# Cross-attention operands in two float32r parts, head pairs in 64-row tiles, and two-bank max slots

### Which function is being tuned?

```python
x = x + _L0_xattn_ref(_layernorm(x), ctx, ctx, Wq, bq, Wk, bk, Wv, bv, Wo, bo)
x = x + _L0_ffn_ref(_layernorm(x), ...)      # causal self-attention, then an 8-expert top-2 FFN

def _L0_xattn_ref(q, k, v, ...):             # q: 1024 x 128, k = v = ctx: 6404 x 128
    qh, kh, vh = split(q @ Wq + bq), split(k @ Wk + bk), split(v @ Wv + bv)   # 16 heads of 8
    attn = softmax(einsum('bhqd,bhkd->bhqk', qh, kh) / sqrt(8))
    out = einsum('bhqk,bhkd->bqhd', attn, vh)
    return out.reshape(1, 1024, 128) @ Wo + bo
```

### What does the change do?

- Queries and keys are split in two parts of type float32r (4 bytes) instead of three of bfloat16. 4 products x 8 dimensions make 32 rows, 35 with the maxima. The max pass uses the 35 rows too, with zeros in the last three.
- Two heads of a group lie at rows 0 and 64 of the array, and a matmul names its tile by `tile_position`. A max slot is two PSUM banks, one for each head of a pair, filled by two matmuls ("hi" at row 64, "lo" at row 0) of 128 x 512 and reduced by one VectorE instruction of 128 x 2 x 512. There are 2 such slots instead of 4 of one bank; a unit has 104 of them, 8 narrower (2 x 260).
- Keys go to DRAM and come back chunk by chunk (512 keys), and the max pass of unit 0 is woven with the projections of keys and values. The value bias is added at the end to the output instead of to each value. Values are read from `V` directly, without a copy on GpSimd.
- The last 4 keys of a unit are 2 matmuls of 128 rows from a staging tile `TK`.
- All loops of cross-attention are unrolled from one list of items, which TensorE, ScalarE and VectorE all follow.

```diff
+PAIRS = HG // 2
+SPLIT = 2
+TERMS = SPLIT * SPLIT * HD
+MROWS = 3
+ROWS = TERMS + MROWS
...
+KRING = 6
...
-SLOTS = 4
+SLOTS = 2
...
+def order1():
+    items = [("ln", 0), ("nx", 0), ("k", 0), ("xt", 0), ("k", 1), ("q", 0), ("k", 2), ("k", 3)]
+    halves = {1: ("ln", 1), 2: ("nx", 1), 3: ("xt", 1), 4: ("q", 1)}
+    slot = lambda u, i, x: [(w, u, i) + divmod(x, PAIRS) for w in ("hi", "lo")]
+    for c in range(CHUNKS):
+        for x in range(QB * PAIRS):
+            items += slot(0, c, x)
+            if x == 1 and c + 4 < CHUNKS:
+                items.append(("k", c + 4))
+            if x == 3 and c in halves:
+                items.append(halves[c])
+            if x == 5:
+                items.append(("v", c))
+    items += [("parts", 0), ("vt", 0)]
+    side = [(u, i, x) for u in range(1, UNITS) for i in range(CHUNKS) for x in range(QB * PAIRS)]
+    held = []
+    def take(weight):
+        got = []
+        while side and weight > 0:
+            u, i, x = side.pop(0)
+            got += slot(u, i, x)
+            weight -= 1 if i < CHUNKS - 1 else 0.5
+            if (i, x) == (CHUNKS - 1, QB * PAIRS - 1):
+                got.append(("parts", u))
+                if u == UNITS - 1:
+                    held.append(("rows", u))
+            if (i, x) == (0, 2):
+                held.append(("rows", u - 1))
+        return got
+    items += take(3) + [held.pop()] + take(2 * LAG - 3)
+    for u in range(UNITS):
+        for kt in range(KT):
+            a, b = take(1), take(1)
+            items += [("score", u, kt, 0)] + a[:1] + [("score", u, kt, 1)] + a[1:]
+            items += [("score", u, kt, 2)] + b
+            items += held
+            held.clear()
+            if kt or u:
+                items.append(("values", u, kt - 1) if kt else ("values", u - 1, KT - 1))
+            if u and kt == 0:
+                items.append(("end", u - 1))
+            items.append(("score", u, kt, 3))
+            if kt == 0:
+                items.append(("tail", u))
+            if u and kt == 1:
+                held.append(("out", u - 1))
...
+    return items + [("values", UNITS - 1, KT - 1), ("end", UNITS - 1), ("out", UNITS - 1)]
...
-        kparts = nc.dram_tensor("kparts", [PARTS, P, SKP], BF16, kind="Internal").ap()
-        qparts = nc.dram_tensor("qparts", [PARTS, P, N], BF16, kind="Internal").ap()
+        way0 = 2 * (output_use(UNITS - 2) % SLOTS)
+        WAY = [[1, 3, way0], [1, 3, 3]]
+        kparts = nc.dram_tensor("kparts", [SPLIT, P, SK], F32, kind="Internal").ap()
+        qparts = nc.dram_tensor("qparts", [SPLIT, P, N], F32, kind="Internal").ap()
...
+        keys = shared(("KS0", [P, PAIRS, SK], F32R), ("KS1", [P, PAIRS, SK], F32R))
+        _, ctxT, K3 = shared(("KS0_below", [P, PAIRS, SK], F32R), ("ctxT", [P, SK], F32),
+                             ("K3", [P, KRING, SPLIT, CW], F32R))
+        assert SK + KRING * SPLIT * CW <= PAIRS * SK
...
-        QU = sb("QU", [P, 3, HG, QH], BF16)
+        [QU] = shared(("QU", [P, 3, PAIRS, QH], F32R))
+        QUf = sb("QUf", [P, 3 * PAIRS * QH * 2], BF16)
+        TK = sb("TK", [P, NG, PAIRS, P], F32R)
...
-                src = qparts[:, :, half * QH:(half + 1) * QH].rearrange("j (h d) n -> j d h n", d=HD)
-                for j in range(PARTS):
-                    for i in range(PARTS):
-                        r = (PARTS * j + i) * HD
-                        put(QU[r:r + HD, u % 3, :, :], src[i, :, g * HG:(g + 1) * HG, :], qu_in[u % 3])
-            def stage_keys(g, parts=range(PARTS)):
-                src = kparts.rearrange("j (h d) n -> j d h n", d=HD)
-                for j in parts:
-                    for i in range(PARTS):
-                        r = (PARTS * j + i) * HD
-                        put(keys[g % 2][r:r + HD, :, :], src[j, :, g * HG:(g + 1) * HG, :], keys_in[g % 2])
-            for c in range(CHUNKS):
-                sp.wait_ge(S["k_p3"], c + 1)
+                for i in range(SPLIT):
+                    src = qparts[i, g * HG * HD:(g + 1) * HG * HD, half * QH:(half + 1) * QH]\
+                        .rearrange("(t r d) n -> r d t n", t=PAIRS, d=HD)
+                    for j in range(SPLIT):
+                        for r in range(2):
+                            row = 64 * r + (SPLIT * j + i) * HD
+                            put(QU[row:row + HD, u % 3, :, :].bitcast(F32), src[r], qu_in[u % 3])
+            def stage_keys(g, a, w, s):
+                for j in range(SPLIT):
+                    src = kparts[j, g * HG * HD:(g + 1) * HG * HD, a:a + w]\
+                        .rearrange("(t r d) n -> r d t n", t=PAIRS, d=HD)
+                    for i in range(SPLIT):
+                        for r in range(2):
+                            row = 64 * r + (SPLIT * j + i) * HD
+                            put(keys[g % 2][row:row + HD, :, a:a + w].bitcast(F32), src[r], s)
...
+            def store_keys(c):
+                sp.wait_ge(S["k_l"], c + 1)
                 a, w = c * CW, cwidth(c)
-                put(kparts[:, :, a:a + w].rearrange("j p n -> p j n"), K3[:, c % KRING, :, 0:w], kstored[c % KRING])
...
+            def first_stage(c):
+                sp.wait_ge(kstored[c % KRING], 16 * (c // KRING + 1))
+                stage_keys(0, c * CW, cwidth(c), first_keys[c])
+            def store_queries(half):
+                sp.wait_ge(S["q_l"], half + 1)
+                q = slice(half * QH, (half + 1) * QH)
+                put(qparts[:, :, q].rearrange("j p n -> p j n"), q3[:, :, q].bitcast(F32), S["q3stored"])
+                sp.wait_ge(S["q3stored"], 16 * (half + 1))
+            store_keys(0)
+            first_stage(0)
+            store_queries(0)
             stage_queries(0)
...
+            for c in range(1, CHUNKS):
+                store_keys(c)
+                if c >= 2:
+                    first_stage(c - 1)
+                if c == 7:
+                    store_queries(1)
+                    stage_queries(1)
+                    stage_queries(2)
+            first_stage(CHUNKS - 1)
+            sp.wait_ge(S["ones_set"], 5 + 2 * HG)
+            stage_tail()
...
+            pool.memset(QU[32:64, :, :, :].bitcast(F32), 0.0).then_inc(S["ones_set"], 1)
+            pool.memset(QU[96:128, :, :, :].bitcast(F32), 0.0).then_inc(S["ones_set"], 1)
+            for c in range(CHUNKS):
+                for r in range(2):
+                    pool.memset(keys[0][64 * r + TERMS:64 * r + ROWS, :, c * CW:c * CW + cwidth(c)].bitcast(F32), 1.0)\
+                        .then_inc(S["key_ones"], 1)
+            pool.wait_ge(S["key_ones"], 2 * CHUNKS)
...
-            def stage(u, kt, slot):
-                if u or not (isinstance(kt, int) and kt < STEP):
-                    pool.wait_ge(S["av_done"], APU * u + kt - 1)
-                g = u // NHALF
-                pool.tensor_copy(VST[:, slot, :, 0:VC], V[:, bass.ds(kt, 1), g * HG:(g + 1) * HG, :]
-                                 .rearrange("k a h c -> k (a h) c")).then_inc(S["vst_ready"], 1)
-            for u in range(UNITS):
-                stage(u, 0, 0)
-                stage(u, 1, 1)
-                with pool.Fori(0, TURNS) as i:
-                    for j in range(STEP):
-                        stage(u, i * STEP + (j + 2), (j + 2) % STEP)
...
+            for item in ITEMS1:
+                what, u = item[:2]
+                if what == "ln":
+                    ln_sqrt(u + 1, half_blocks[u])
+                if what == "k":
+                    c, w = u, cwidth(u)
                     act.wait_ge(S["k_proj"], c + 1)
                     if c >= KRING:
                         act.wait_ge(kstored[c % KRING], 16 * (c // KRING))
-                    act.activation(K3[:, c % KRING, 0, 0:w], ps[:, score_bank(c), 0:w], ACT.Identity,
-                                   bias=cols[:, 1:2]).then_inc(S["k_p1"], 1)
...
+                    act.activation(K3[:, c % KRING, 0, 0:w], ps[:, proj_bank(item), 0:w], ACT.Identity,
+                                   bias=cols[:, 1:2]).then_inc(S["k_h"], 1)
+                if what == "q":
+                    q = slice(u * QH, (u + 1) * QH)
+                    act.wait_ge(S["q_f32"], u + 1)
+                    act.activation(q3[:, 0, q], qf[:, q], ACT.Copy).then_inc(S["q_h"], 1)
...
+                if what == "rows":
+                    n = USE1[item]
+                    act.wait_ge(S["p1_ready"], n + 1)
+                    act.activation(QU[TERMS:ROWS, u % 3, :, :], ps[TERMS:ROWS, 2 * (n % 2):2 * (n % 2) + 2, :], ACT.Copy)\
                        .then_inc(S["shift_rows"], 1)
...
+                if what == "score":
+                    kt, h = item[2:]
+                    k = APU * u + kt
+                    if h == 0 and KT * u + kt >= STEP:
+                        back = KT * u + kt - STEP
+                        act.wait_ge(S["av_done"], APU * (back // KT) + back % KT + 1)
+                    n = SPU * u + (h if kt == 0 else 1 + HG * kt + h)
```

(204 more changed lines are left out.)

500 lines of the change are left out of this document (160 added, 340 removed).

### Where does the old version spend its time?

How to read it: one execution, slowest core, us unless ns; L and a number is a source line. 1 busy time by engine, 2 the same in 40 slices (tenths; PEclk the granted TensorE clock), 3 DMA queues, 4 the chain that set the end, 5 groups by cost and what they waited for, 6 DMA issues and landing times.

```text
span 1743.2 us, 37404 instructions
## 1 busy us (share of the span) xinstructions
PE 1602.3 (92%) x8918; PEld 557.8 (32%) x8918; DVE 1328.1 (76%) x2812; ACT 1028.2 (59%) x1982; POOL 91.0 (5%) x411
## 2 busy tenths in 40 slices
PE   7069999999999999999999999999999968888899
PEld 4012223333333333333333333333322234332333
DVE  7069989999999999999999999999942076781533
ACT  4000047767776776777777677767788925457433
POOL 0000000000000000000000000000001000000000
PEclk9555579999999999999999999999999977799999
DMA  8555100000003300000420000000001325000000
GB/s 235 73 123 59 21 1 0 0 7 0 0 0 51 42 0 8 0 0 0 60 32 0 7 0 0 10 10 0 0 1 31 55 43 134 1 1 1 0 0 12
DMA packets 26280, 44.32 MB, mean 25 GB/s; under 512 B 3468, under 2 KB 22644, under 8 KB 24588
## 3 DMA queue, kind: packets, MB, share of 16 engines
q1 hardware_dynamic: 26236, 43.76, 13.9%
HBM read 35.95 MB, written 7.82 MB: 25 GB/s over the span
## 4 chain that ended last, share of the span: by engine, by line
PE 79%; DVE 8%; ACT 6%; DMA 4%; issue 3%; ACTq 0%; SPq 0%; DVEq 0%
PE ps L1089 26%; PE ps L1114 20%; PE ps L1103 18%; ACT PR L583 3%; PE ps L1409 3%; PE ps L1378 3%; DMA QU<-qparts 2%; DVE C L1005 2%; DVE PM L829 2%; PE ps L1335 2%; PE ps L1367 2%; PE ps L1354 1%; DMA qparts<-PR 1%; ACT KS L672 1%; PE ps L1125 0%
## 5 line engine op out<-in xcount | busy, mean ns | idle before, releaser
L829 DVE TENSOR_REDUCE PM<-ps 128x388 f32 (+1 forms) x2176 | 1055.0, 552 | 146.5 <-PE ps L1089 138.3
L583 ACT ACTIVATE PR<-ps 128x512 f32<-128x512 f32 (+2 forms) x1792 | 905.9, 591 | 352.3 <-PE ps L1103 293.5
L1089 PE MATMUL ps<-KS,QU 72*128 (+1 forms) x2176 | 726.6, 353 | 60.4 <-DMA QU<-qparts 55.8
L1103 PE MATMUL ps<-QU,KS 99*128 99x512 bf16 x1600 | 586.6, 383 | 9.1 <-ACT PR L583 8.3
L1114 PE MATMUL ps<-PR,VST 128*32 128x512 f32 x3200 | 428.6, 608 | 4.2 <-ACT PR L583 4.2
L1089 PEld LDWEIGHTS ps<-KS,QU 72*128 72x128 bf16 x2176 | 211.8, 98 | 562.6 <-DVE PM L829 271.2
L1103 PEld LDWEIGHTS ps<-QU,KS 99*128 (+1 forms) x1600 | 152.7, 98 | 236.0 <-issue 116.6
L536 POOL COPY VST<-V 128x36 f32 (+1 forms) x400 | 88.1, 220 | 1294.7 <-PE ps L1114 1238.0
L599 ACT ACTIVATE QU<-ps 3x512 bf16<-3x512 f32 x16 | 9.4, 586 | 212.1 <-PE ps L1125 211.9
L1005 DVE TENSOR_REDUCE C<-ps 128x1 f32<-128x128 f32 (+7 forms) x128 | 91.8, 752 | 32.7 <-PE ps L1337 31.6
L1114 PEld LDWEIGHTS ps<-PR,VST 128*32 128x32 f32 x3200 | 63.1, 108 | 118.9 <-issue 95.9
(11 more groups left out here) (147 smaller groups left out, 480.7 us busy)
## 6 DMA issues: line engine op xcount, KB each, us to landing
KS<-kparts SPq DMA_DIRECT2D x36, 402.0 KB
kparts<-KS SPq DMA_DIRECT2D x12, 384.0 KB, 3.1
KS<-in_ctxT SPq DMA_DIRECT2D x12, 256.0 KB, 5.1
KS<-in_padrows SPq DMA_DIRECT2D x2, 1356.8 KB
QU<-qparts SPq DMA_DIRECT2D x72, 32.0 KB
KS<-q2parts SPq DMA_DIRECT2D x18, 128.0 KB
KS<-k2parts SPq DMA_DIRECT2D x18, 128.0 KB
KS<-in_fc1T SPq DMA_DIRECT2D x1, 2048.0 KB, 18.3
```

What stands on the lines that cost most here:

```text
L583: act.activation(dst, src, ACT.Exp).then_inc(S["exp_done"], 1)
L829: dve.tensor_reduce(PM[:, h, qb, at], ps[:, bank, 0:MW], AX.X, ALU.max).then_inc(S["p1_free"], 1)
L1089: pe.matmul(ps[:, bank, 0:MW], QU[0:PROD, u % 3, h, qb * P:(qb + 1) * P], keys[(u // NHALF) % 2][0:PROD, h, bass.ds(k0, MW)], start=True, ...
L1103: pe.matmul(ps[:, bank, :], keys[(u // NHALF) % 2][0:ROWS2, h, bass.ds(kt * P, P)], QU[0:ROWS2, u % 3, h, :], start=True, stop=True).then_ ...
```

### How fast was the old version?

| | |
|---|---|
| Time, median of 3 runs | 1739.59 us (1738.56 to 1742.61) |
| Span of the profiled execution | 1743.2 us |
| PE (TensorE) busy | 1602.3 us, 92%, 8918 matmul records |
| DVE (VectorE) busy | 1328.1 us, 76% |
| ACT (ScalarE) busy | 1028.2 us, 59% |
| POOL (GpSimd) busy | 91.0 us, 5% |
| Mean granted TensorE clock | 0.922 of full speed |
| HBM read, written | 35.95 MB, 7.82 MB |

### Faster or slower?

Change in run time: +9.3%.

The changed kernel takes 1941.6 us (median of 4 executions, 1890.6 to 1970.3) where the kernel before takes 1741.1 us: the ratio is 1.0926, 95% interval 1.0844 to 1.1007, slower. The spread is part of the result. Executions differ in how much of them is spent at full TensorE clock: mean clocks of 0.815, 0.801, 0.766 and 0.765 go with 1890.6, 1913.3, 1970.3 and 1969.9 us. The ratio counts the two with the higher clocks. The execution profiled is the one of 1969.9 us (span 1968.0, mean clock 0.765).

What follows compares the result with a forecast made beforehand. The prediction took TensorE and VectorE to bound the steady part together, with VectorE setting the pace after the change. Steady units, start and last pass gave 1740 - 133 - 65 - 5 = 1537 us; predicted 1535 us, 8 in 10 between 1455 and 1630.

Steps and rivals of the forecast that it cites:

- 19 us in each of seven passes: Steady score passes: each unit falls from about 147 us to about 128 us, 7 x 19 = 133 us saved.
- a milder risk is that a less busy TensorE loses clock: TensorE's clock: named as a risk milder than the strongest rival, with no size or chance of its own.
- Float32r and the row tiles: TensorE's scores and max tiles: float32r streams as bfloat16, pairs at rows 0 and 64 overlap, so they halve.
- The strongest rival: TensorE: float32r takes several passes, row tiles don't overlap; 200 us or more per unit, near 2150 us; slower overall 0.08.
- VectorE's need per unit: VectorE in a steady unit: reductions save about 16 us; with maxima, rows and output it needs near 118 us.
- The 128 us for a pass at full clock: Steady unit: VectorE sets the pace at near 118 us; with some 8% lost to handovers, about 128 us.
- The start: First max pass, woven by chunk: starts near 25 us, VectorE-bound with some 15 us of splits beside it; 65 us saved.
- the prediction's own marks, 235 and 165 us: End of the first max pass: about 235 us before the change, near 165 us after it.
- The last pass: Last score pass: stays on ScalarE and "loses a few us" of its time, entered as -5 in the sum.

### Why was the prediction wrong?

The prediction was 1535 us (1455 to 1630), faster with a chance of 0.91. Measured: 1941.6 us against 1741.1. Two steps failed: the clock, which cost about 190 us and turned a kernel as fast as before into a slower one, and the time of a score pass at full clock, where the prediction saved 19 us in each of seven passes and the runs show 2.6 (146.2 instead of 148.8 us).

**The main cause: with 35 rows instead of 72 and 99 in use, the products no longer keep TensorE's clock at full.** For stretches of whole score passes the granted clock is 0.50, the lower of its two levels (1.2 instead of 2.4 GHz). A pass then takes 222 us instead of 147. In the profiled execution three of the eight passes are so, and lose 78, 77 and 83 us against the kernel before; the total difference is 225 us. With 64 rows in each half of the array, 29 of them ones against zeros, and everything else the same, the kernel took 1749.4 us. With another order of the score tiles the pair of runs was 2145.7 us (35 rows) and 1704.5 us (64 rows). Neither the columns of the value matmuls (32 instead of 9: 1905 to 2331 us; 9 instead of 32 in the kernel before: 1736.4 us) nor the short waits in each step (fewer of them: 2145.7 us) brought it about.

The rows don't settle the clock by themselves. With 35 rows the same instructions also ran whole passes at full clock in the same execution, and which passes did so changed from one execution to the next. What moves the clock from one level to the other, and whether the type float32r has a part in it, was not tested.

The first step that failed is the one that took full clock for granted: "a milder risk is that a less busy TensorE loses clock" had no term in the sum, and by its wording it needed an engine with more idle time. TensorE was not less busy. From 800 to 950 us in the changed kernel it is busy all the time at half clock:

```profile
800.00:950.00 150.00, 149.98 (x546) 49.51 (x539) 78.85 (x69) 68.78 (x133) 0.00 (x0) 0.50 0.00 1
```

The kernel before had a hint, though a weak one. Its first max pass, with only the 72-row products, ran at 0.50 from start to end although TensorE showed as busy 38.7 of 40 us. Those records overlap: by an estimate, the 86 tiles of 388 columns are 27.8 us of streaming at 1.2 GHz, so the array didn't stream all the time.

The Trainium skill, in "TensorE: Matmul & The Clock Gate", section "What's actually happening", says that the clock depends on how busy TensorE has been recently. The traces don't agree with this if busy means the busy time of the profile: the clock was 0.50 with 35 rows and TensorE busy 149.98 of 150 us, and 1.00 with 64 rows and TensorE busy 182.95 of 200 us.

**Float32r and the row tiles: right.** The prediction took float32r to stream like bfloat16 and two tiles at rows 0 and 64 to overlap. Two stretches at half clock, with one slot (two matmuls) and two slots (four) filled:

```profile
34.96 0.79 PE L1052 MATMUL ps<-KS,QU 35*128 35x512 f32 x2 [1.55 <-DVE PM L892]
...
139.36 1.22 PE L1052 MATMUL ps<-KS,QU 35*128 35x512 f32 x4
```

The second pair adds 0.43 us, which is 512 columns at 1.2 GHz: one pass, two matmuls at once. The strongest rival that the prediction named, several passes and no overlap, had its time near 2150 us. The 1941.6 us measured are not a part of that: the slow stretches are slow by the clock.

**VectorE's need per unit: right.** Forecast 118 us, measured 120 to 122 us busy (two reductions of 1,024 columns in 2.36 us). But the prediction had VectorE set the pace, and it doesn't: at full clock it makes 2.9% of the chain of waits.

**The 128 us for a pass at full clock: too low, the second step that failed.** The prediction took VectorE's 118 us, added 8% for handovers, and so saved 7 x 19 = 133 us. Measured were 146 us for a pass at full clock, where the kernel before took 148.8. So the kernel with 64 rows, with its clock back, still took 1749.4 us and not 1535. TensorE's own part fell to some 2.2 us of a 2.81 us step (half of the 4.45 us that a step takes at half clock, where TensorE never waits). But the order of the list gave the saving back: a score tile behind the value matmuls meets banks that ScalarE hasn't emptied (0.66 us of waiting in a step), and ScalarE then starves during the value matmuls. The fourth score tile put ahead of the value matmuls, with 64 rows, brought a pass to 138.8 us. That accounts for 7 us; the last 11 us to 128 were not pursued (VectorE still waits 0.29 us in a step of 2.65).

**The start: 65 us forecast, 17 measured** (first score tile at 214.6 instead of 231.6 us; the prediction's own marks, 235 and 165 us, lie 70 apart and not 65). The max pass did start early, at 29 us, but its reductions lasted until 186 us, not 165: 10.5 us for a chunk of which 9.1 are reductions, and waits for the keys' parts and the projections at half clock. Then 21 us more went in a place that the prediction did not look at:

```profile
186.13 21.58 POOL L589 MEMSET KS<- 3x12808 f32 x2 [150.88 <-PE ps L1189]
...
187.07 9.87 DVE L781 CAST C<-C 128x16 bf16<-128x16 f32 x1
...
196.97 0.17 DVE L782 TENSOR_TENSOR C<-C 128x16 f32<-128x16 f32 x1
197.18 10.58 DVE L781 CAST C<-C 128x16 bf16<-128x16 f32 x1
207.78 0.18 DVE L782 TENSOR_TENSOR C<-C 128x16 f32<-128x16 f32 x1
```

The two casts of 16 columns take 0.18 us elsewhere. Here each lasts until one of GpSimd's two fills of the rows of ones (21.58 us together) is over, and the first score pass waits for them. The Trainium skill, in "SBUF — State Buffer", section "SBUF: two separate sides", says that VectorE in a two-port mode and GpSimd lock a shared pair of ports for a whole instruction, and the other blocks. The trace agrees: each cast ends with a fill, and the subtraction between them takes 0.17 us. That the casts ran in such a mode is taken from this match; no row names the mode.

**The last pass: a few us of gain forecast, 83 us lost.** It has scores and values only, and the clock was 0.59 on average from 1410 to 1620 us. This part came back only partly with 64 rows: 152.7 us against 115.8 before. The clock still fell to half there, from the start of the pass to 1260 us and from 1287 to 1317 us. A second difference is in the code: the kernel before used a fourth bank for score tiles in its last pass, and the changed kernel has three. At full clock a step of that pass takes 2.59 us against 1.97, with ScalarE idle for 0.52 us of it, where ScalarE had no gap before. That the bank makes the difference, and how the 37 us divide, was not tested. This part is why a kernel whose middle passes are faster than before ended at 1749.4 us.

### What carries over to other kernels?

Before matmul operands are packed into fewer rows, read whether TensorE's clock is full where they run; a packing that saves array time can lose more by the clock (a pass of 222 us at half clock against 147 at full). Rows that add nothing to the sum, up to the tile's height, cost no time here (a step of 2.82 us against 2.81) and gave about 190 us back. Look at the last stage of a pipeline by itself: here it lost a fourth score bank with the change, and a step at full clock took 2.59 us instead of 1.97. Judge a tightening of the order only with the clock in sight: the same edit saved 45 us with 64 rows and cost about 200 us with 35.

### What did the runs show of the hardware that was not expected?

- In these runs the granted clock followed the rows that the matmuls name and not the busy time, and rows whose products are all zero counted: 29 rows of ones against zeros per tile turned mean clocks of 0.71 to 0.815 (eight executions) into 0.906 to 0.919 (four).
- The clock stays at a level for long with the same instructions in one execution: over 220 us at half (755 to 987 us) and over 400 us at full (988 to 1400 us). Up to the last pass it changed near the ends of passes (444, 597, 748, 973 and 1421 us): it rose at 444, 598, 742 and 987 us and fell at 578, 731, 755 and 1401 us. Executions of the same program range from 1890.6 to 2067.1 us.
- The weight load of a float32r tile of 128 columns takes 184 ns for 35 rows and 183 ns for 64 (median), that of a bfloat16 tile of 99 rows 98 ns.
- A cast of 128x16 on VectorE took 10.58 us instead of 0.18 while GpSimd filled 3 rows of 12,808 elements.
